# Slot tiles on GpSimd's queue, ranks from three products, earlier weight requests and a store by tile in a four-layer decoder kernel

## The edit

In the routed block, the loads and stores of slot tiles are issued by GpSimd instead of the sync engine, whose queue keeps the expert weights; in the last layer it also stores each finished tile of the output, and the last block falls away. The ranks come from one product with the strictly triangular matrix over all tiles at once, one with ones over the sums of earlier tiles, which VectorE makes by three additions with doubling distance, and one for the totals. In the attention layers the norm block's sync queue requests the first group's weights ahead of the context, and the second group's behind it; it does not wait for them or for the context, and the attention block waits for each half of the context by itself. In the linear attention of layer 0 these first loads are the value weights and bias.

```diff
@@ -97,7 +97,7 @@
-def norm_block(env, name, split=None, quantised=False, load_context=False, rows=None):
+def norm_block(env, name, split=None, quantised=False, load_context=None, rows=None):
@@ -120,10 +120,11 @@
                 def _(sp):
+                    load_context(sp, 0)
                     for b in range(BATCH):
                         sp.dma_start(env.ctxT[:, :, b * CTX:(b + 1) * CTX],
-                                     env.io["ctxT"][:, :, b * CTX:(b + 1) * CTX]).then_inc(env.ctx_loaded, 16)
-                        sp.wait_ge(env.ctx_loaded, 16 * (b + 1))
+                                     env.io["ctxT"][:, :, b * CTX:(b + 1) * CTX]).then_inc(env.ctx_loaded[b], 16)
+                    load_context(sp, 1)
@@ -667,7 +668,9 @@
         total, inv, pick = sb("total", [P, TILES, 2]), sb("inv", [P, TILES, 2]), sb("pick", [P, PICKS, TILES, EX])
-        both, slot, at = sb("both", [P, TILES, EX]), sb("slot", [P, TILES, EX]), sb("at", [P, PICKS, TILES])
+        slot, at = sb("slot", [P, TILES, EX]), sb("at", [P, PICKS, TILES])
+        chain, earlier = sb("chain", [P, 3, 4 + TILES, EX]), sb("earlier", [P, 1 + TILES, EX])
+        both = chain[:, 0, 4:4 + TILES, :]
         ones, before = sb("ones", [P, P]), sb("before", [P, P])
@@ -691,11 +694,11 @@
                 pe.wait_ge(chosen, 1)
-                for t in range(TILES + 1):
-                    for u in range(min(t, TILES - 1) + 1):
-                        last = nc.tensor.matmul(rank_ps[:, t, :], before[:] if u == t else ones[:], both[:, u, :],
-                                                start=(u == 0), stop=(u == min(t, TILES - 1)))
-                last.then_inc(ranked, 1)
+                rank = rank_ps[:, 0:TILES, :].rearrange("p t e -> p (t e)")
+                nc.tensor.matmul(rank, before[:], both.rearrange("p t e -> p (t e)"), start=True, stop=False)
+                pe.wait_ge(chosen, 2)
+                nc.tensor.matmul(rank, ones[:], earlier[:, 0:TILES, :].rearrange("p t e -> p (t e)"), start=False, stop=True)
+                nc.tensor.matmul(rank_ps[:, TILES, :], ones[:], earlier[:, TILES, :], start=True, stop=True).then_inc(ranked, 1)
@@ -732,6 +735,8 @@
+                link(nc.vector.memset(chain[:], 0.0), wait=False)
+                link(nc.vector.memset(earlier[:], 0.0), wait=False)
                 dve.wait_ge(counting, 1)
@@ -750,7 +755,11 @@
                                                  ALU.is_equal), wait=(p == PICKS - 1))
-                link(nc.vector.tensor_tensor(both[:], pick[:, 0], pick[:, 1], ALU.add))
+                link(nc.vector.tensor_tensor(both, pick[:, 0], pick[:, 1], ALU.add))
+                dve.sem_inc(chosen, 1)
+                for n in range(3):
+                    to = earlier[:, 1:, :] if n == 2 else chain[:, n + 1, 4:, :]
+                    link(nc.vector.tensor_tensor(to, chain[:, n, 4:, :], chain[:, n, 4 - 2 ** n:4 + TILES - 2 ** n, :], ALU.add))
                 dve.sem_inc(chosen, 1)
@@ -787,7 +796,7 @@
-def routed_block(env, name, slots, weights, load_weights, E):
+def routed_block(env, name, slots, weights, load_weights, E, out=None):
@@ -805,7 +814,7 @@
     h_turned, h_copied = env.sem("h_turned"), env.sem("h_copied")
-    y_done, y_copied, added = env.sem("y_done"), env.sem("y_copied"), env.sem("added")
+    y_done, y_copied, added, out_stored = env.sem("y_done"), env.sem("y_copied"), env.sem("added"), env.sem("out_stored")
     with ExitStack() as local:
@@ -822,23 +831,12 @@
             def _(sp):
-                def load_x(i):
-                    if i >= XS:
-                        sp.wait_ge(x_turned, i - XS + 1)
-                    sp.dma_start(xg[:, i % XS, :], env.x_slots[i * P:(i + 1) * P, :]).then_inc(x_loaded[i % XS], 16)
-
-                def store_y(i):
-                    sp.wait_ge(y_copied, i + 1)
-                    sp.dma_start(env.y_slots[i * P:(i + 1) * P, :], y_sb[:, i % YS, :]).then_inc(stored[i % YS], 16)
-
                 load_weights(sp)
-                sp.wait_ge(slots.scattered, 16 * PICKS * TILES)
-                for i in range(XS):
-                    load_x(i)
-                for i in range(I):
-                    if i + XS < I:
-                        load_x(i + XS)
-                    store_y(i)
+                if out is not None:
+                    for t in range(TILES):
+                        sp.wait_ge(added, PICKS * (t + 1))
+                        sp.dma_start(out[:, t, :], env.x[:, t, :]).then_inc(out_stored, 16)
+                    sp.wait_ge(out_stored, 16 * TILES)
@@ -927,6 +925,22 @@
             def _(pool):
+                def load_x(i):
+                    if i >= XS:
+                        pool.wait_ge(x_turned, i - XS + 1)
+                    nc.gpsimd.dma_start(xg[:, i % XS, :], env.x_slots[i * P:(i + 1) * P, :]).then_inc(x_loaded[i % XS], 16)
+
+                def store_y(i):
+                    pool.wait_ge(y_copied, i + 1)
+                    nc.gpsimd.dma_start(env.y_slots[i * P:(i + 1) * P, :], y_sb[:, i % YS, :]).then_inc(stored[i % YS], 16)
+
+                pool.wait_ge(slots.scattered, 16 * PICKS * TILES)
+                for i in range(XS):
+                    load_x(i)
+                for i in range(I):
+                    if i + XS < I:
+                        load_x(i + XS)
+                    store_y(i)
                 for n in range(YS):
@@ -1114,7 +1128,26 @@
-def streamed_attention_block(env, name, aT, keep_mask=None, wo_dram=None, rows_of_output=()):
+class GroupWeights:
+
+
+    def __init__(self, env, name, local):
+        def sb(n, shape):
+            return local.enter_context(env.nc.sbuf_tensor(f"{name}_{n}", shape, F32))
+
+        env.prefix = f"{name}_weights"
+        self.loaded = [env.sem(f"w_loaded{s}") for s in range(2)]
+        self.tiles = {n: sb(n, [P, 2, m]) for n, m in (("wk", DC * P), ("wq", DC * P), ("wv", DC * P),
+                                                       ("bk", 1), ("bq", 1), ("bv", P))}
+
+    def load(self, env, sp, f):
+        s = f % 2
+        for n in ("wk", "bk", "wq", "bq", "wv"):
+            sp.dma_start(self.tiles[n][:, s], env.io[n][f]).then_inc(self.loaded[s], 16)
+        sp.dma_start(self.tiles["bv"][:, s], env.io["bv"][f].partition_broadcast(P)).then_inc(self.loaded[s], 16)
+
+
+def streamed_attention_block(env, name, aT, weights, keep_mask=None, wo_dram=None, rows_of_output=()):
@@ -1178,7 +1211,7 @@
     highs = {item: j for j, item in enumerate(it for it in bank_order() if it[1] not in (*VALUES, SUMS))}
-    w_loaded = [env.sem(f"w_loaded{s}") for s in range(2)]
+    w_loaded = weights.loaded
     stacked = [env.sem(f"stacked{h}") for h in range(HG)]
@@ -1197,8 +1230,7 @@
         qh, ql = sb("qh", [P, SEQ], F32R), sb("ql", [P, SEQ], F32R)
-        wk, wq, wv = (sb(n, [P, 2, DC * P]) for n in ("wk", "wq", "wv"))
-        bk, bq, bv = sb("bk", [P, 2, 1]), sb("bq", [P, 2, 1]), sb("bv", [P, 2, P])
+        wk, wq, wv, bk, bq, bv = (weights.tiles[n] for n in ("wk", "wq", "wv", "bk", "bq", "bv"))
         ones, inv, total = sb("ones", [P, HD]), sb("inv", [P, SEQ]), sb("total", [P, HG, SEQ])
@@ -1215,12 +1247,6 @@
             def _(sp):
-                def load_weights(f):
-                    s = f % 2
-                    for to, of in ((wk, "wk"), (bk, "bk"), (wq, "wq"), (bq, "bq"), (wv, "wv")):
-                        sp.dma_start(to[:, s], io[of][f]).then_inc(w_loaded[s], 16)
-                    sp.dma_start(bv[:, s], io["bv"][f].partition_broadcast(P)).then_inc(w_loaded[s], 16)
-
                 def stack(n):
@@ -1239,9 +1265,7 @@
-                load_weights(0)
                 stack(0)
-                load_weights(1)
                 if less_max_rows:
@@ -1249,7 +1273,7 @@
                         sp.wait_ge(product_free, place[2 * f - 1, QUERIES] + 1)
-                        load_weights(f + 1)
+                        weights.load(env, sp, f + 1)
                     if less_max_rows and n + 1 < SETS:
@@ -1342,10 +1366,11 @@
-                pe.wait_ge(env.ctx_loaded, 16 * BATCH)
+                pe.wait_ge(env.ctx_loaded[0], 16)
                 for n, i in FIRST_ITEMS[:EARLY]:
...
                         chunk(n, i, c)
+                pe.wait_ge(env.ctx_loaded[1], 16)
                 for j in range(EARLY * DC):
@@ -1561,7 +1586,7 @@
-def linear_attention_block(env, name, heads_out, ternary, partial, rows, scratch):
+def linear_attention_block(env, name, heads_out, ternary, partial, rows, scratch, values_by):
@@ -1584,8 +1609,8 @@
     ROW_STEPS = 6
-    ctx_loaded, wv_loaded, w_loaded, maps_loaded = (env.ctx_loaded, env.sem("wv_loaded"), env.sem("w_loaded"),
-                                                    env.sem("maps_loaded"))
+    ctx_loaded, w_loaded, maps_loaded = env.ctx_loaded, env.sem("w_loaded"), env.sem("maps_loaded")
+    wv, bv, wv_loaded = values_by
     cleared, v_psum, v_done = env.sem("cleared"), env.sem("v_psum"), env.sem("v_done")
@@ -1599,7 +1624,7 @@
```

(39 more changed lines are left out.)

## What the kernel has to compute

```python
x = x + tanh(g_xattn[l]) * xattn_l(layernorm(x), ctx)      # l = 0..3; l = 0 is linear, l = 1 masked
x = x + tanh(g_ffn[l]) * ffn_l(layernorm(x))               # l = 0 ternary, 1 product keys, 2 and 3 experts

# layer 2, 8 experts of width 256
top_logits, top_idx = top_k(xf @ w_gate, 2)
weights = softmax(top_logits)
out = sum_k weights[k] * ((silu(xf @ wi_0[e_k]) * (xf @ wi_1[e_k])) @ wo[e_k])

# layer 3, 8 experts of width 352 beside a shared one of width 1408
probs = softmax(x @ gate_w.T)
routing_weights, selected_experts = top_k(probs, 2)
out = shared(x) * sigmoid(x @ shared_gate_w.T)
for e in range(8):
    out += w_e[:, None] * (silu_and_mul(x @ w13[e].T) @ w2[e].T)
```

## Where the time went without the edit

| | |
|---|---|
| median of 3 runs | 3363.66 us (3357.4 to 3370.97) |
| profiled execution | 3366.63 us, span 3364.9 us |
| mean granted TensorE clock | 0.907 of full speed |
| TensorE busy | 2767.1 us, 82% of the span |
| VectorE busy | 1700.3 us, 51% |
| ScalarE busy | 1175.2 us, 35% |
| GpSimd busy | 869.5 us, 26% |
| DMA packets | 104973, 232.33 MB |
| slot tile load `L_ffn_xg<-x_slots`, sync queue | 46 issues, 256 KB each, 2.8 us to landing |
| slot tile store `y_slots<-L_ffn_y_sb`, sync queue | 46 issues, 256 KB each, 2.0 us to landing |

### One profiled run, no edit

The page is one execution under the profiler, slowest core; times in us unless marked ns, Lnnn a source line. Parts: engine busy times, 40 slices in busy tenths (PEclk is TensorE's granted clock), DMA queues, the critical chain, the costliest instruction groups (busy, mean ns, idle before and its releaser), DMA issues. The chain is left out here.

```text
span 3364.9 us, 35825 instructions
## 1 busy us (share of the span) xinstructions
PE 2767.1 (82%) x11731; PEld 1704.2 (51%) x11731; DVE 1700.3 (51%) x2977; ACT 1175.2 (35%) x2497; POOL 869.5 (26%) x331
## 2 busy tenths in 40 slices
PE   6998697999653699997899986595899986996695
PEld 3555585644222466554555533573554534775463
DVE  2453675577657898974456544113456544322012
ACT  0111221566515787860143442021244451210110
POOL 0000000588131101000166660102266660410002
PEclk9998898999977799998899988597999997898897
DMA  5130121422100101011312210524321210212423
GB/s 213 63 106 22 69 75 67 105 67 57 51 28 0 51 26 50 26 38 50 87 45 52 57 45 0 218 89 138 87 53 43 57 45 18 102 35 102 149 68 106
DMA packets 104973, 232.33 MB, mean 69 GB/s; under 512 B 22128, under 2 KB 26736, under 8 KB 103408
## 3 DMA queue, kind: packets, MB, share of 16 engines
q1 hardware_dynamic: 99696, 213.59, 20.9%
q0 software_dynamic: 5120, 16.78, 1.5%
HBM read 142.74 MB, written 30.67 MB: 52 GB/s over the span
## 5 line engine op out<-in xcount | busy, mean ns | idle before, releaser
L1450 POOL TENSOR_TENSOR L_attn_total<-L_attn_total,L_attn_probs 128x2048 f32<-128x2048 f32 x120 | 546.7, 4556 | 150.8 <-ACT L_attn_probs L1405 146.2
L1484 DVE TENSOR_REDUCE L_attn_row_max<-L_attn_rows_ps 128x1 f32<-128x512 f32 x512 | 335.5, 684 | 266.8 <-PE L_attn_rows_ps L1291 263.7
L1405 ACT ACTIVATE L_attn_probs<-L_attn_s_ps 128x512 f32<-128x512 f32 x512 | 292.2, 596 | 420.2 <-PE L_attn_s_ps L1311 415.1
L1311 PE MATMUL L_attn_s_ps<-L_attn_q_stack,L_attn_k_stack 98*128 98x512 f32 (+1 forms) x768 | 379.8, 531 | 39.6 <-DMA L_attn_q_stack<-L_attn_ml 34.2
L432 PE MATMUL L_ffn_hidden<-L_ffn_x_high,L_ffn_up_high 128*128 128x512 f32 (+1 forms) x704 | 301.1, 428 | 88.1 <-DVE L_ffn_routes L350 54.1
L316 ACT ACTIVATE L_ffn_sums<-sims 128x128 f32<-128x128 f32 x1024 | 315.4, 389 | 50.3 <-DVE L_ffn_routes L329 26.0
L1450 POOL TENSOR_TENSOR L_attn_total<-L_attn_probs 128x2048 f32<-128x2048 f32 x20 | 92.8, 4638 | 824.1 <-ACT L_attn_probs L1405 824.1
L432 PE MATMUL L_ffn_hidden<-L_ffn_x_low,L_ffn_up_high 128*128 128x512 f32 (+1 forms) x704 | 279.3, 397 | 0.0
L1311 PEld LDWEIGHTS L_attn_s_ps<-L_attn_q_stack,L_attn_k_stack 98*128 98x128 f32 (+1 forms) x768 | 142.3, 195 | 265.6 <-issue 127.7
L1324 PE MATMUL L_attn_o_ps<-L_attn_probs,L_attn_values 128*32 128x512 f32 x1536 | 211.6, 624 | 26.8 <-ACT L_attn_probs L1405 22.9
L453 PE MATMUL L_ffn_y<-L_ffn_down_in,L_ffn_h 128*128 128x512 f32 x512 | 229.1, 593 | 2.0 <-DVE L_ffn_h L554 2.0
(11 more groups left out here) (264 smaller groups left out, 4365.1 us busy)
## 6 DMA issues: line engine op xcount, KB each, us to landing
L_attn_k_stack<-L_attn_kh SPq DMA_DIRECT2D x192, 128.0 KB, 2.4
L_attn_ctxT<-in_ctxT SPq DMA_DIRECT2D x8, 2048.0 KB, 8.0
L_attn_abs_in<-in_L_ffn_w SPq DMA_DIRECT2D x12, 1024.0 KB, 9.7
L_attn_k_stack<-L_attn_kl SPq DMA_DIRECT2D x96, 128.0 KB, 2.4
L_attn_q_stack<-L_attn_qh SPq DMA_DIRECT2D x192, 64.0 KB, 2.0
L_ffn_xg<-x_slots SPq DMA_DIRECT2D x46, 256.0 KB, 2.8
y_slots<-L_ffn_y_sb SPq DMA_DIRECT2D x46, 256.0 KB, 2.0
L_ffn_up_all<-in_L_ffn_w SPq DMA_DIRECT2D x16, 704.0 KB, 15.2
```

Of the source, the lines that this page charges most:

```text
L1311: nc.tensor.matmul(s_ps[:, v % S_SLOTS, :], k_stack[0:depth, n % 2, h, kt * P:(kt + 1) * P], q_stack[0:depth, n % 2, h, :], start=True, st ...
L1405: nc.scalar.activation(probs[:, g % P_SLOTS, h, :], s_ps[:, v % S_SLOTS, :], ACT.Exp, **kinds).then_inc(exp_done, 1)
L1450: nc.gpsimd.tensor_tensor(total[:], first, probs[:, g % P_SLOTS], ALU.add).then_inc(added, 1)
L1484: nc.vector.tensor_reduce(row_max[:, r // HALVES_K, r % HALVES_K:r % HALVES_K + 1], rows_ps[:, r % R_SLOTS, :], AX_X, ALU.max, negate=True ...
```

## Expected

Most of the span was taken as TensorE work left alone, the change acting where TensorE stands still between stages; 41 + 31 + 28 + 5 - 12 = 93 us less gave 3271 us, range 3243 to 3305.

## Measured

New time over old: 0.9677, so faster.

The changed kernel takes 3256.35 us (3252.57 to 3265.89, 4 runs) beside 3367.31 us for the kernel before, measured with it (4 runs); the ratio is 0.9677, with a 95% interval of 0.9642 to 0.9712. By the ratio that is about 109 us less, inside the predicted range of 3243 to 3305 us.

A forecast was written before the change was run, and what follows sets the result against it.

The forecast's parts named there:

- The slot tiles of the last stage come 41 us sooner: Last layer's experts: on GpSimd's queue the first slot tile starts once expert 0 has landed, not all weights; 41 us less.
- The ranks: Both expert layers: VectorE's 18.05 us wait gives way to about 2.5 us of products and additions; 31 us less together.
- The attention layers: Four attention layers: weights requested earlier cut TensorE's 34.6 us idle before its first product to about 1.5 each; 28 us less.
- The store by tile: End of kernel: of 9.1 us after the last addition, mostly the whole output's store, storing by tile takes off 5 us.
- GpSimd's slower issues: Routed stages: slower GpSimd issues cost 0.4 us for 20 tiles, 8 us, plus 4 us at starts and ends.
- The strongest way to the other side: Both routed stages: GpSimd's issues and landings lose 2.2 us or more on each of 46 tiles; 3370 us; slower 0.03.

## Review

### Why the prediction was right, and which of its terms were off

The prediction was 3271 us, from a sum of 93 us less; measured were 3256.35 us, about 109 less. The main cause of the outcome is that eight waits between stages became shorter: the wait for the first slot tile in the last stage, those for the ranks in two layers, those ahead of the first product in four attention layers, and the one for the final store. The largest is the first slot tile: 52.2 us from the first weight's issue to the first gate product before, 10.8 us after. With one part taken back at a time the kernel took 31 us more (slot tiles on the sync queue), 36 (44 small rank products), 37 (late first attention weights) and 6 (output stored whole). The four add up to 110 us, beside 109 for the whole change, so they are independent within the noise. The intervals of the kernel with the output stored whole and of the changed one overlap; there the trace decides, with 10.7 us from the last addition to the end instead of 3.4.

- *The slot tiles of the last stage come 41 us sooner.* Right in mechanism. Before, TensorE waited until all eight experts' weights had landed, since the tiles' loads stood behind them on the sync queue: 52.2 us from the first weight's issue to the first gate product. Now it waits for expert 0 alone, 10.8 us. That is 41.4 us less, and 3.9 of them were lost again: the first products were granted 0.62 of full speed over 8.1 us, where it had been 0.74 (5.06 and 2.94 us instead of 3.66 and 2.37, 2.0 us), and two slot tiles landed late in the stream of weights (1.9 us). So 37.5 us remain of the 41. Exchanging the queues, weights on GpSimd's and tiles on the sync queue, gave 3257.79 us, the same within the intervals; so what counts is that the tiles do not stand behind the weights. The Trainium skill, "DMA: Bandwidth & Descriptors", section "Queues, rings and completion order", says that each DMA engine takes turns between the queues for which it has work, a packet at a time; this case's traces fit that, for four slot tiles on a queue of their own, on which TensorE waited amid the weights, landed 6.6 to 10.7 us after their issue, and not behind all of the weights.
- *The ranks: 15.5 us in each expert layer.* Right, and a little low. From VectorE's sum of the picks to its first use of the ranks it took 19.4 us before, and 2.3 and 2.4 us after, so 17 us less in each layer. The granted clock was 0.50 in these stretches before and after; what fell away is small products. With the small products put back it was 36 us in all.
- *The attention layers: 28 us, from TensorE's idle time of 34.6 us before its first product in the four layers.* The idle time went to 5.3 us, 29.3 less, as forecast. The term was too small, because it priced only the idle time. The products that follow it also became faster: in layer 3 the first 16 took 8.88 us before, behind 9.1 us of idle time and granted 0.80, and 7.11 us after, behind 1.3 us and granted 1.00. In layers 0 and 1 the granted clock over these first products rose from 0.97 to 1.00 and from 0.73 to 1.00, in layer 2 only from 0.71 to 0.75; over the four layers they took 6.9 us less. So layers 0, 1 and 3 lost 10.0, 8.7 and 9.3 us, where 7 had been forecast for each on average. Layer 2 showed no gain in the profiled execution (517.6 us beside 517.5), in which TensorE was granted 0.50 over 20 us; in four other executions of the same code it took 509.9 to 511.5 us, about 7 less.
- *The store by tile: 5 us.* Right within 1 us: 5.7 us less between the last addition and the end, and 1.0 us more from the first gather to the last addition; 6 us with the part put back.
- *GpSimd's slower issues: 8 us lost to the pace of layer 2, and 4 us at starts and ends.* This was the step that failed. The price, 0.97 us for an issue and 0.3 us between two, was taken from indirect DMAs. A plain DMA is issued on GpSimd in 0.54 us, the next one follows at once, and the tile lands 3.2 us after its issue, while 4.1 us are left from the issue until TensorE needs it. Layer 2's routed stage kept its pace of 5.8 us a tile, and layer 2's experts took 232.6 us in this kernel, and 232.6 and 232.5 us with the tiles on the sync queue. What is left are 1.1 us more from the last scatter to the first tile turned in layer 2, and 0.7 us more from the last tile's copy to the first gather in layer 3: under 2 us in place of 12.

Together: of the cost of 12 us forecast, 10 did not come; the ranks gave 3 us more, the attention layers about 7 more, from the products at the higher clock; and the first slot tile gave 3.5 us less than its 41. That carries the gain from 93 to about 109 us. All but the last of these misses lie on one side, and the kernel came out 15 us under the 3271 forecast. The 2 us by which layer 0's feed-forward part was shorter are no part of this: the change does not touch it, and the same code took 210.0 to 212.2 us from one execution to the next.

The strongest way to the other side, that GpSimd's issues and landings would hold TensorE up on every tile, did not come about in either stage: in layer 2 the pace stayed, and in layer 3 two tiles of 23 were late, by 1.9 us together. The issue of each took 0.54 us; it was the landing, 6.6 and 7.9 us after it, that came late. The loads also went out later than their buffers allowed: tile 4's was issued 19 us after tile 1 had left the buffer, behind GpSimd's wait for the outcome of tile 0. Whether loads ahead of the stores would save the 1.9 us was not tested.

### What to carry to other kernels

Where a stage loads much that is needed late and a little that is needed first, look in the chain at what stands ahead of the small load on its queue, and give it a queue of its own; either queue may be the one that moves. An idle time of TensorE costs more than its length where the products behind it run at the lower clock, so read both from the timeline; a shorter idle time does not always bring the clock back, as the first products of the last stage became slower here (8.0 us instead of 6.0) though the wait for them had become 41 us shorter. Price an issue from a row of the same kind of DMA, as an indirect one took nearly twice as long on GpSimd as a plain one.

### What was not expected of the hardware

- A plain 256 KB DMA was issued on GpSimd in 0.54 us, with no gap to the next one, and an indirect one in 0.96 us with 0.30 us between two, so the 16 scatters of layer 2 took 20 us, within 30.5 us in which TensorE stood idle before the first slot tile. The change left that wait about as it was (29.4 us before).
- A slot tile that landed 3.2 us after its issue as the median took 6.2 to 8.3 us amid the weights in the changed kernel, and up to 10.7 us with the queues exchanged; the DMA engines were then fully busy, at 350 to 364 GB/s.
- Over a stretch of 20 us near the end of layer 2's attention, TensorE was granted 0.50 of full speed in one execution and 0.84 in another of the same code up to there. That sublayer took 6 to 8 us more in the first (517.6 beside 509.9 to 511.5), so the gain of one sublayer should not be read from one profile.
